# A macaron block on eight cores: a branch hint, new engine orders, new PSUM banks and three more leading zero products

### What does this kernel compute?

```python
x = L0_attn_x                                   # (8, 1024, 256), one sequence per core
x = x + 0.5 * ffn(layernorm(x), w_gate, w_up, w_down)
x = x + attention(layernorm(x), qkv_w, qkv_b, out_w, out_b)
x = x + 0.5 * ffn(layernorm(x), w_gate, w_up, w_down)

def ffn(x, w_gate, w_up, w_down):               # int32 weights, scale 1/127, 256 -> 768 -> 256
    gate = x @ (w_gate / 127).T
    up = x @ (w_up / 127).T
    return (silu(gate) * up) @ (w_down / 127).T

def attention(x, qkv_w, qkv_b, out_w, out_b):   # 16 heads of 16, causal, linear
    q, k, v = split(x @ qkv_w + qkv_b)
    q, k = elu(q) + 1, elu(k) + 1
    context = q . cumsum(k outer v)             # over the tokens
    norm = q . cumsum(k)
    return (context / (norm + 1e-6)) @ out_w + out_b
```

### What does the change do?

Five things are changed together; the arithmetic stays.

- The branch over the second program is written out, and a hint mark stands ahead of the program on each of the five engines. The hint names this branch; its likely side is the target behind the second program.
- `WARM` goes from 14 to 17 leading zero products; the second entry stays at 3.
- PE, DVE, ACT and POOL run their steps in new orders, with other waits between PE's steps.
- The PSUM bank tables are new.
- PE counts the flags after its last down product and not before it; VectorE compares with the limits after the residual of the third quarter.

```diff
-XT_BANK = ((0, 6), (6, 1), (7, 2), (7, 2), (7, 1), (7, 5))
-GATE_BANK = (0, 4, 6, 1, 4, 7, 6, 4, 1, 5, 0, 6, 7, 5, 1, 7, 0, 3, 3, 7, 3, 3, 4, 0)
-UP_BANK = (7, 2, 7, 5, 0, 5, 1, 7, 4, 7, 3, 4, 6, 3, 6, 4, 4, 6, 6, 5, 0, 5, 3, 4)
-DOWN_BANK = ((2, 3), (0, 5), (1, 2), (7, 6))
-QK_BANK = ((7, 3, 7, 1), (1, 7, 0, 0))
-RT_BANK = ((4, 1, 0, 2), (1, 2, 6, 0))
-V_BANK = ((3, 5), (3, 4))
...
-WARM = (14, 3)
+WARM = (17, 3)
...
-        def again_unless_within(eng, program):
-
+        def again_unless_within(eng, hint, program):
+
+            name = f"{eng.engine.name}"
             eng.wait_ge(branch_ready, 1)
             within_limits = eng.value_load(use_split[0:1, 0:1], min_val=0, max_val=1)
-            with eng.If(within_limits == 0):
-                for h in range(2):
-                    eng.wait_ge(x_stored[h], 16 * (2 + h))
-                program(False, 1)
+            entry = nc.cur_bb
+            eng.br_eq(within_limits, 1, on_true=f"within_{name}", on_false=f"again_{name}").branch_hint(hint)
+            nc.switch_bb(f"again_{name}", parent=entry)
+            for h in range(2):
+                eng.wait_ge(x_stored[h], 16 * (2 + h))
+            program(False, 1)
+            eng.br(f"within_{name}")
+            nc.switch_bb(f"within_{name}", parent=entry)
...
+            likely_within = sp.mark_branch_hint_location()
             program(True, 0)
-            again_unless_within(sp, program)
+            again_unless_within(sp, likely_within, program)
             all_stored(0)
...
+            likely_within = act.mark_branch_hint_location()
             program(True, 0)
-            again_unless_within(act, program_in_float32)
+            again_unless_within(act, likely_within, program_in_float32)
 
         @block.vector
         def _(dve):
...
                 first_ln_apply(b, 0)
                 first_ln_apply(b, 1)
+                lo_of_xt(split, b, 1, 0)
                 if split:
                     up16(0)
-                lo_of_xt(split, b, 1, 0)
                 lo_of_xt(split, b, 1, 1)
-                gate_times_up(split, b, 0)
                 if split:
                     up16(1)
                     up16(2)
+                gate_times_up(split, b, 0)
                 gate_times_up(split, b, 1)
...
+                v_bank(split, b, 0, 0)
                 ln_apply(b, 4, 0)
+                v_bank(split, b, 0, 1)
                 ln_apply(b, 4, 1)
-                v_bank(split, b, 0, 0)
                 lo_of_xt(split, b, 4, 0)
-                v_bank(split, b, 0, 1)
                 scan(b, 0, 0)
                 lo_of_xt(split, b, 4, 1)
                 scan(b, 0, 1)
                 mask_states(b, 0)
+                mask_high(b, 0)
                 mask_low(b, 0)
-                mask_high(b, 0)
+                if split:
+                    lo_of_w(1, wo, wo16)
+                mask_high(b, 1)
                 reciprocals(b, 0)
-                mask_high(b, 1)
                 mask_low(b, 1)
                 normalise(split, b, 0)
                 normalise(split, b, 1)
                 scan(b, 1, 0)
                 v_bank(split, b, 1, 0)
+                if split:
+                    largest_down()
                 scan(b, 1, 1)
+                normalise(split, b, 2)
+                normalise(split, b, 3)
                 v_bank(split, b, 1, 1)
-                normalise(split, b, 2)
-                if split:
-                    lo_of_w(1, wo, wo16)
-                normalise(split, b, 3)
-                mask_low(b, 2)
                 attention_residual(split, b, 0, 0)
-                mask_states(b, 1)
                 mask_high(b, 2)
                 attention_residual(split, b, 0, 1)
+                mask_states(b, 1)
+                mask_low(b, 2)
...
-                if split:
-                    largest_down()
-                gate_times_up(split, b, 18)
                 gate_times_up(split, b, 19)
+                if split:
+                    largest_gate_up(0)
+                residual(split, b, 2, 0)
                 gate_times_up(split, b, 20)
-                if split:
-                    largest_gate_up(0)
+                gate_times_up(split, b, 21)
+                if split:
                     largest_out()
-                gate_times_up(split, b, 21)
                 gate_times_up(split, b, 22)
-                if split:
-                    compare_with_limits()
+                lo_of_h(split, b, 22)
+                residual(split, b, 2, 1)
                 last_gate_times_up(split, b, 0)
                 last_gate_times_up(split, b, 1)
-                lo_of_h(split, b, 22)
-                residual(split, b, 2, 0)
                 lo_of_last_h(split, b, 0)
-                residual(split, b, 2, 1)
                 lo_of_last_h(split, b, 1)
                 residual(split, b, 3, 0)
+                if split:
+                    compare_with_limits()
                 last_residuals(split, b)
                 if split:
                     decide()
...
-                keep_clock(4, WARM[0])
+                keep_clock(6, WARM[0])
                 transpose_xn(b, 1, 0)
                 transpose_xn(b, 1, 1)
+                first_gate(split, b, 0)
                 first_up(split, b, 0)
-                first_gate(split, b, 0)
                 first_gate(split, b, 1)
+                gate(split, b, 1)
                 first_up(split, b, 1)
-                gate(split, b, 1)
+                gate(split, b, 2)
                 up(split, b, 1)
-                gate(split, b, 2)
-                pe.wait_ge(h_done, b * N_H + 1 + 2)
                 up(split, b, 2)
+                pe.wait_ge(silu_done, b * N_GU + 2)
+                gate(split, b, 3)
+                pe.wait_ge(h_done, b * N_H + 2 + 2)
                 up(split, b, 3)
-                gate(split, b, 3)
-                pe.wait_ge(silu_done, b * N_GU + 2)
                 gate(split, b, 4)
+                gate(split, b, 5)
                 up(split, b, 4)
-                pe.wait_ge(h_done, b * N_H + 2 + 2)
+                pe.wait_ge(silu_done, b * N_GU + 4)
+                up(split, b, 5)
+                pe.wait_ge(h_done, b * N_H + 3 + 2)
                 down(split, b, 0)
                 down(split, b, 2)
-                pe.wait_ge(h_done, b * N_H + 3 + 2)
-                gate(split, b, 5)
-                pe.wait_ge(h_done, b * N_H + 4 + 2)
-                up(split, b, 5)
-                pe.wait_ge(silu_done, b * N_GU + 3)
+                pe.wait_ge(silu_done, b * N_GU + 6)
                 transpose_xn(b, 2, 0)
-                pe.wait_ge(silu_done, b * N_GU + 4)
...
                 down(split, b, 18)
-                gate(split, b, 22)
-                pe.wait_ge(silu_done, b * N_GU + 22)
-                up(split, b, 22)
-                pe.wait_ge(h_done, b * N_H + 21 + 2)
-                gate(split, b, 23)
                 pe.wait_ge(silu_done, b * N_GU + 23)
                 up(split, b, 23)
-                down(split, b, 15)
                 down_pair(split, b, 21, 0)
-                down(split, b, 17)
+                down(split, b, 20)
                 down_pair(split, b, 22, 0)
                 down(split, b, 19)
-                down(split, b, 20)
                 last_down(split, b, 0)
-                pe.wait_ge(h_done, b * N_H + 25 + 2)
+                down_pair(split, b, 21, 1)
+                down_pair(split, b, 22, 1)
+                last_down(split, b, 1)
+                pe.wait_ge(res_done, b * N_DN + 7)
                 if split:
                     count_flags()
-                down_pair(split, b, 22, 1)
-                down_pair(split, b, 21, 1)
-                last_down(split, b, 1)
```

More of the change, by code:

```diff
@@ L38 @@
 NL = len(LIMITS)
-XT_BANK = ((0, 6), (6, 1), (7, 2), (7, 2), (7, 1), (7, 5))
-GATE_BANK = (0, 4, 6, 1, 4, 7, 6, 4, 1, 5, 0, 6, 7, 5, 1, 7, 0, 3, 3, 7, 3, 3, 4, 0)
-UP_BANK = (7, 2, 7, 5, 0, 5, 1, 7, 4, 7, 3, 4, 6, 3, 6, 4, 4, 6, 6, 5, 0, 5, 3, 4)
-DOWN_BANK = ((2, 3), (0, 5), (1, 2), (7, 6))
-QK_BANK = ((7, 3, 7, 1), (1, 7, 0, 0))
-RT_BANK = ((4, 1, 0, 2), (1, 2, 6, 0))
-V_BANK = ((3, 5), (3, 4))
[L48 to L53, removed]
+XT_BANK = ((1, 6), (5, 3), (4, 3), (3, 4), (6, 5), (7, 4))
+GATE_BANK = (4, 7, 6, 7, 4, 5, 0, 1, 5, 6, 7, 7, 6, 0, 7, 0, 3, 0, 3, 5, 0, 6, 0, 5)
+UP_BANK = (3, 0, 2, 0, 1, 7, 5, 4, 2, 3, 5, 5, 7, 1, 6, 5, 3, 0, 0, 5, 4, 5, 1, 0)
+DOWN_BANK = ((6, 2), (2, 1), (1, 2), (4, 7))
+QK_BANK = ((7, 6, 7, 5), (6, 7, 1, 4))
+RT_BANK = ((7, 1, 4, 0), (1, 7, 4, 0))
+V_BANK = ((2, 4), (2, 3))
+KT_BANK = ((6, 0), (7, 0))
+OUT_BANK = ((0, 0), (3, 5))
+ST_BANK = (2, 5)
+DEN_BANK = (0, 4)
+SC_BANK = ((4, 5, 2, 3), (2, 3, 6, 7), (6, 7, 4, 5), (3, 4, 1, 2))
+NUM_BANK = ((5, 6), (5, 6), (2, 3), (4, 5))
 CHECK_BANK = 4
@@ L470, in program @@
                 if split:
-                    clear_v(1)
+                    clear_v(0)
                 lo_of_h(split, b, 3)
@@ L478, in program @@
                 lo_of_h(split, b, 9)
```

(215 more changed lines are left out.)

47 lines of the change are left out of this document (20 added, 27 removed).

### What did one profiled run look like?

One profiled execution on the slowest core, in us unless ns is written; L12 is line 12 of the kernel. 1 busy time (PEld: TensorE's weight loads), 2 busy tenths in 40 slices (PEclk: granted clock), 3 DMA queues, 4 the chain that ended last, 5 costly groups with the idle time before them and its releaser, 6 DMA issues.

```text
span 138.3 us, 4597 instructions; the slowest of 8 cores (134.9 to 138.3 us)
## 1 busy us (share of the span) xinstructions
PE 124.5 (90%) x1935; PEld 80.1 (58%) x1935; DVE 100.0 (72%) x232; ACT 65.6 (47%) x120; POOL 68.5 (50%) x92
## 2 busy tenths in 40 slices
PE   6949999999999999799999999699899999999910
PEld 2326446756477648565688776565664755557800
DVE  7692589398996569975939769966599599496530
ACT  4034661627569686578795210080443852555000
POOL 7120367704479167699987265246336540653000
PEclk9995998899999999999999999999999999999997
DMA  4899972000000000000000000000000000000440
GB/s 95 208 285 314 193 186 87 5 0 0 0 0 5 0 2 0 0 7 5 5 5 5 5 7 5 5 0 5 5 5 0 0 0 0 5 0 0 152 152 14
DMA packets 4840, 6.10 MB, mean 44 GB/s; under 512 B 464, under 2 KB 3792, under 8 KB 4816
## 3 DMA queue, kind: packets, MB, share of 16 engines
q1 hardware_dynamic: 4816, 5.77, 15.5%
HBM read 4.72 MB, written 1.05 MB: 42 GB/s over the span
## 4 chain that ended last, share of the span: by engine, by line
PE 77%; DVE 7%; issue 4%; DMA 3%; POOL 3%; ACT 2%; POOLq 0%; DVEq 0%
PE ps L1221 26%; PE ps L1292 15%; PE ps L1313 13%; PE ps L1479 5%; PE ps L1437 4%; PE ps L1458 3%; DMA xr<-x 3%; PE ps L1263 2%; PE ps L1241 2%; PE ps L1327 1%; PE ps L1373 1%; PE ps L1382 1%; DVE stats L799 1%; PE ps L1414 1%; PE ps L1393 1%
## 5 line engine op out<-in xcount | busy, mean ns | idle before, releaser
L415 POOL TENSOR_TENSOR hT<-h,hT 128x512 f16<-128x512 f32 x19 | 22.9, 1204 | 27.8 <-ACT hT L562 27.4
L1221 PE MATMUL ps<-xT,wu 128*128 128x512 f16 x92 | 23.4, 384 | 0.0
L1292 PE MATMUL ps<-xT,wg 128*128 128x512 f16 x92 | 23.2, 384 | 0.0
L1313 PE MATMUL ps<-wd,hT 128*128 128x256 f16 x168 | 21.4, 276 | 0.0
L555 ACT ACTIVATE silu<-ps 128x512 f32<-128x512 f32 x24 | 14.1, 593 | 14.1 <-PE ps L1292 10.7
L855 DVE SCALAR_TENSOR_TENSOR h<-ps,silu 128x512 f32<-128x512 f32 x23 | 15.4, 686 | 7.3 <-ACT silu L555 2.3
L562 ACT ACTIVATE hT<-h 128x512 f16<-128x512 f32 x23 | 14.2, 627 | 11.2 <-DVE h L855 11.2
L1313 PEld LDWEIGHTS ps<-wd,hT 128*128 128x128 f16 x168 | 16.6, 99 | 4.8 <-issue 0.3
L1221 PEld LDWEIGHTS ps<-xT,wu 128*128 128x128 f16 x92 | 9.0, 99 | 9.7 <-issue 1.2
L1292 PEld LDWEIGHTS ps<-xT,wg 128*128 128x128 f16 x92 | 9.1, 99 | 9.3 <-issue 0.6
L844 DVE TENSOR_TENSOR xT<-ps,xT 128x512 f16<-128x512 f32 x12 | 8.1, 690 | 5.8 <-ACT xT L548 5.8
(11 more groups left out here) (117 smaller groups left out, 217.6 us busy)
## 6 DMA issues: line engine op xcount, KB each, us to landing
xr<-x SPq DMA_DIRECT2D x4, 256.0 KB, 7.3
wg<-w_gate SPq DMA_DIRECT2D x3, 256.0 KB, 6.5
wu<-w_up SPq DMA_DIRECT2D x3, 256.0 KB, 7.9
wd<-w_down SPq DMA_DIRECT2D x1, 768.0 KB, 10.1
wqkv<-w_qkv SPq DMA_DIRECT2D x1, 768.0 KB, 11.7
out<-xr SPq DMA_DIRECT2D x3, 256.0 KB, 2.3
wo<-w_out SPq DMA_DIRECT2D x1, 256.0 KB, 11.6
out<-xr SPq DMA_DIRECT2D x2, 128.0 KB, 1.8
```

Source lines behind the costliest of these rows:

```text
L415: nc.gpsimd.tensor_tensor(hT16[:, s // KF, s % KF, 1, :], h32[:, n % 2, :], hT16[:, s // KF, s % KF, 0, :], ALU.subtract).then_inc(h_lo_do ...
L1221: last = nc.tensor.matmul(dst, stationary, moving, start=(i == 0), stop=(i == len(terms) - 1))
L1292: last = nc.tensor.matmul(ps[:, GATE_BANK[n], :], stationary, moving, start=(i == 0), stop=(i == len(terms) - 1))
L1313: last = nc.tensor.matmul(dst, part, (wd16 if split else wd)[:, k, :], start=(k == 0 and r == 0 and t % 2 == 0), stop=(k == KF - 1), skip_ ...
```

### What were the times without the change?

| what | us |
|---|---|
| median of 3 runs (lowest to highest) | 140.49 (140.34 to 142.29) |
| the profiled execution's own time | 140.11 |
| span of its slowest core, core 1 | 138.3 |
| spans of the eight cores | 134.9 to 138.3 |
| PE busy | 124.5 (90%) |
| DVE, POOL, ACT busy | 100.0, 68.5, 65.6 |

### What happened to the run time?

Change in run time: -2.8%.

| | before | changed |
|---|---|---|
| median of 4 runs, us | 140.54 | 136.94 |
| lowest to highest, us | 140.34 to 142.29 | 135.79 to 139.01 |
| ratio, 95% interval | | 0.972 [0.964, 0.980] |
| profiled execution's own time, us | 140.11 | 136.97 |
| span of its slowest core, us | 138.3 (core 1) | 135.2 (core 3) |

The last two rows of the table are taken from the timeline of every core of the profiled executions: the end of VectorE's `use_split` copy is the time of the decision, and what is left of the span is the tail. The two executions differ by 3.1 us, and the mean tail fell by 3.05 us, so the gain is behind the decision. Ahead of it nothing was won.

A forecast was written before the change was run, and what follows sets the result against it. PE was taken to bound the body, busy for 124.5 of 138.3 us. From 140.5 us, minus 2.6 (tail), minus 1.1 (start), plus 0.2 (flag count), it forecast 137.0 us, range 133.4 to 140.8.

The forecast's parts named there:

- The tail: End of the span, after the decision: PE getting past its branch over the second program holds it; 2.6 us won.
- That it is PE that is late: Closing wait at the end: SyncE, its stores landed, waits another 3.5 us for PE's queue, so PE's branch is the tail.
- The start: After the zero products: three more fill PE's 1.38 us gap and may avoid the half-clock stretch; 1.1 us won, cause unsure.
- The late flag count: Between last product and decision: flags counted after the last product cost 0.2 us.
- The new orders and banks: Body: perhaps 1 us won, as easily lost at a wait placed too early; counted as nothing.

The follow-up runs named there:

- first four experiments: Old kernel with the hint alone (ratio 0.977), with the branch written out unhinted (0.997), with 17 zero products (1.001); changed kernel without the hint (1.001).

### Why the total was right although steps of it missed

**Main cause.** The kernel became 2.8% faster (ratio 0.972 [0.964, 0.980]) because of the branch hint. On a second chip, the hint alone on the old kernel gave a ratio of 0.977 [0.969, 0.985], and everything but the hint gave 1.001 [0.997, 1.006]. The time from the decision (VectorE writes the word on which every engine then branches) to the end of the span fell from 5.36 to 2.31 us in the mean of the cores, by 3.05 us, and the rest of the span did not get shorter (131.22 and 131.50 us to the decision).

**The tail, forecast at 2.6 us won: right in cause, somewhat small.** The prediction read it from one line, SyncE waiting 3.5 us for PE's queue after its stores had landed, and took it for PE getting past its branch. The same branch without its hint left the wait at 3.2 to 3.6 us and the ratio at 0.997, with the hint 0.2 us; with the hint on every engine but PE the wait was 3.1 to 3.7 us, so PE's unhinted branch by itself holds the end that long. The 2.6 us in the sum were the author's estimate from that 3.5 us line, and no run shows them; what the runs showed in their place is a mean tail shorter by 3.05 us and a closing wait down from 3.1 to 3.5 us to 0.2. Packets on the two DMA queues that the profile marks as instruction, q8 and q14, show where in the tail the time lay. The kernel before, core 1, has its decision at 133.0; these queues from 134 to 135 us, and all packets from 135 to 137 us:

```profile
q8 instruction: 1, 0.02, 10.2%
q14 instruction: 3, 0.02, 9.7%
```

```profile
DMA packets 0, 0.00 MB, mean 0 GB/s; under 512 B 0, under 2 KB 0, under 8 KB 0
```

With the hint alone, core 1, the decision is at 131.54 and the span ends at 133.5; the instruction queues from 133 us on:

```profile
q8 instruction: 1, 0.02, 8.5%
q14 instruction: 3, 0.02, 8.4%
```

In finer windows these four packets stand between 134.8 and 135.0 us in the kernel before, and between 133.4 and 133.7 us with the hint, at the very end of the span: in both they come some 1.9 us after the decision. So up to there nothing changed, which suggests that loading the word and reaching the branch take as long as ever; what goes is the stretch behind these packets, 3.4 us on this core of the kernel before. As an estimate the stall at the unhinted branch is about 3.1 us here: 5.36 - 2.31 = 3.05 us of mean tail in the changed kernel, and 5.36 - 2.18 = 3.18 us between the written-out branch without and with its hint. Why the branch takes so long without its hint, and what the hint does, the runs do not show.

The four packets come with the hint and without it, so they are not what tells a stalled branch. Two later ones are. The kernel before, core 1, from 135 to 140 us:

```profile
q8 instruction: 1, 0.02, 1.5%
q14 instruction: 1, 0.01, 0.7%
```

They stand at 137.6 us (q14) and 138.6 us (q8), about the end of the span at 138.3. All eight cores of the four kernels without a hint have both, and no core of the two kernels with the hint on all engines has either. With the hint on PE alone the one on q8 is gone, with the hint on all but PE the one on q14. So PE's late packet goes with PE's own hint, and the other one with the hints of the other engines. What these packets carry is not shown.

**That it is PE that is late: only half right.** The prediction took the name in SyncE's closing wait for the culprit. With the hint on PE alone the tail was still 4.79 us and the line still named PE; with the hint on all but PE it was 5.36 us, as with none. PE is the last by some 0.6 us (5.36 - 4.79), but the others without the hint hold the end for 4.79 us as well, and of the sets of engines tried the hint paid in full, with a tail of 2.18 to 2.31 us, only where all had it.

**The start, forecast at 1.1 us won: missed, nothing was won.** The step said that PE's idle 1.4 us after the zero products let the clock fall to half from about 10 to 13.6 us, and that three more products would keep it up. The half-clock stretch did go: in the profiled execution of the kernel before three of eight cores had it, in that of the changed kernel none. But half clock also came later, between 85 and 95 us, on one core before and on two after; all that lies ahead of the decision took 131.50 us in the mean of the cores against 131.22 before, and on the slowest cores the stretch at 0.81 from 18 to 33 us grew by about as much (1.4 to 2.8 us, an estimate from the granted clocks) as the half clock had cost (1.7 us).

That filling the gap is what removed the stretch is not shown. On the slowest cores the gap shrank from 1.4 to 0.4 us chiefly because VectorE's first tile came earlier, the transposes beginning at 7.79 and not 8.64 us; the zero products ended at 7.40 against 7.27 us, not 1.3 us later. With 17 products alone in the old kernel the ratio was 1.001 [0.998, 1.005], on the second chip, where the first transposes wait for VectorE and begin at 7.7 to 8.2 us with 14 products and with 17, and where no profiled core had half clock near the start with 14 products either. And the clock doesn't follow the length of the gap. On the first chip half clock came with gaps of 2.2, 1.4 and 1.0 us and not with 1.5, 1.5 and 1.9; on a third chip, still with 14 products, it came on two cores with gaps of 2.0 and 1.5 us and not on one with 2.5 us. On the other hand none of the 24 cores profiled with 17 products had it, so it stays open whether more zero products keep it away; no run shows them to win time. The step read a cause from two rows that stood one after the other on one core, and the other cores of the same trace already gave reason to doubt it.

**The late flag count, forecast at 0.2 us lost: nothing.** From the last product to the decision it is 1.22 us in both kernels: PE's two products for the count (131.87 to 132.07 us, changed kernel, core 3) and VectorE's last two residuals (131.98 to 132.74 us) run side by side.

**The new orders and banks, forecast at zero: right.** Everything but the hint came to 1.001. The waits do differ: between 10 and 130 us PE's listed gaps add up to 3.7 us on the slowest core before and 5.2 us after, the largest a stop of 1.4 and 1.8 us in the products of scores and values. But that is one core of each: on the second chip PE's idle time from 10 to 129 us went the other way, from 5.35 us (old orders, 17 products) to 4.38 us (new orders, no hint) in the mean of the cores. Parts that win and lose within that 1.001 were not separated.

So the sum of -2.6, -1.1 and +0.2, 3.5 us won, met the measured 3.6 us closely, but in part by luck, with errors that cancel: the tail gave 3.05 us of mean span where 2.6 was counted, and the start gave none where 1.1 was counted. The 0.5 us left over lie inside the interval of the ratio.

### What carries over to other kernels?

Read the stretch behind the last busy instruction: where no engine works, the stores have landed and the closing wait lasts microseconds (3.1 to 3.5 us on the cores of this kernel before), a taken branch over a second program is a suspect. Try the hint on every engine: here it won about 3.1 us of 140 on all five, and on PE alone left a tail of 4.79 us of 5.36. Before a clock stretch is put down to a gap, look at the other cores of the same trace, which have the same program and other gaps (here half clock came with a gap of 1.0 us and not with one of 1.9), and at what the clock does later in the span. In a closing wait of all engines the queue that the profile names need not be the late one: here it was PE's, for 3.1 us, also where PE had its hint.

### What did the runs show of the hardware that was not expected?

- SyncE, whose second program is short, waited for its stores (0.5 us) and then for the others also where it had no hint, so it had passed its branch by then. The end of the kernel before came another 3.1 to 3.5 us later (its closing wait for PE's queue on the eight cores). The second programs of the four other engines are long; that the length is the reason was not tried by itself.
- The late instruction packets, one on q8 and one on q14 more than 3 us behind the decision, tell whose branch stalled: the one on q8 goes away with PE's hint and the one on q14 with the hints of the other engines, on all eight cores of every kernel profiled.
- No instruction packet beyond the usual ones was seen ahead of the decision in the hinted kernels: 15 and 4 packets on q8 and q14 between 10 and 120 us, the same as without the hint, and the counts stay the same up to 128 us. What the hint sets off ahead of the decision is not seen in these traces.
- The granted clock of 0.81 came with PE busy nearly throughout (14.6 to 15.0 of the 15 us from 18 to 33): for those 15 us on four cores of the changed kernel's execution (mean 0.81 to 0.82) and on two of the kernel before (0.82 and 0.83), both on one die whose two other cores stood at 1.00 meanwhile, with PE busy for 14.7 and 15.0 us. On the chip of the first four experiments the clock stood at 1.00 in every stretch from 14 to 60 us. So when it comes seems to belong to chip and execution more than to the kernel's order, and is a reason to compare ratios from one chip.
- Half clock (0.50) came a second time in some executions, between 85 and 95 us, while PE was busy again after sparse work in the attention part: on core 3 of the kernel before (0.50 from 89 to 91 us, PE busy for 2.0 of them after 1.6 of the 3 us up to 88) and on two cores of the changed kernel (core 1, 0.50 from 91 to 93 us; core 4, 0.50 from 88 to 91 us), which made up for some of what the start had shed.
